# Scores of query tile 0: two 256-column products over both parts of the keys, and an addition on VectorE

## The chip, the cores and the metric

The kernel runs on one Trainium2 chip, on all 8 of its cores. Each core takes one of the 8 sequences of 512 tokens and works alone; nothing is exchanged. The metric is the device time in microseconds (us) of the slowest core. Inputs, outputs and the accuracy asked for are float32.

## What is computed

One transformer block with attention and feed-forward side by side. With `xn = layernorm(x)`:

```python
q = rope((xn @ Wq.T).reshape(B, T, H, Dh))   # T = 512, H = 16 heads, Dh = 128
k = rope((xn @ Wk.T).reshape(B, T, H, Dh))
v = (xn @ Wv.T).reshape(B, T, H, Dh)
scores = jnp.einsum('bthd,bshd->bhts', q, k) * scale
scores = jnp.where(causal, scores, -jnp.inf)
attn = jax.nn.softmax(scores, axis=-1)
y = jnp.einsum('bhts,bshd->bthd', attn, v).reshape(B, T, H * Dh)
out = x + y / 3.0 @ Wo.T + ffn(xn)           # silu(gate) * up, then down; 1408 wide
```

## The kernel before

**Numbers in two parts.** The matmuls work on operands of the type fp32r, and the kernel keeps float32 accuracy with two of them for each value. Every operand `a` of a product is split in a high part (ScalarE copies it to fp32r, index `HI` = 0) and a low part (VectorE or GpSimd subtracts: `a - high`, index `LO` = 1). A product `a b` is then three matmuls into one sum: low x high, high x high, high x low. Low x low is left out. Each matmul loads a 128x128 stationary operand (LDWEIGHTS, engine row PEld) and then streams up to 512 columns of the moving one.

**Heads.** The loop `for s in range(H)` runs over the 16 heads. For head s TensorE issues, in this order written out by hand: `scores(s)`, the q and k projections of head s+1 (`project`, L232), `transpose_probs(s)` (L548), one tile of the next group's values or of an output projection (L232), `attend(s)` (L566), and in groups 1 and 2 (heads 4 to 11) one more output tile. Then come four output tiles and the feed-forward part.

**Scores.** A head's queries are four tiles of 128 rows. Query tile i is stationary and meets the keys 0 to 128(i+1), so the four products are 512, 384, 256 and 128 columns wide. `SCORE_AT` places them in the three PSUM banks `p_sc[0..2]` (bank, first column, width) and `SCORE_ORDER` gives the order: tile 3 fills bank 0, tiles 2 and 0 share bank 1, tile 1 has bank 2. `scores` issues 12 matmuls at L536, three for each tile, and signals `score_done` once for each bank. Queries and keys lie in `qk`, shape [128, 2 (q, k), 2 (high, low), 512].

**Softmax.** VectorE takes the banks in `masked_max` (L995): one custom reduction for each tile adds the mask, scales, writes `probs` in SBUF and leaves the row's extreme in `neg_max` (each is followed by a short accumulator read). ScalarE runs `exps` (L746) tile by tile in the same `ORDER`, VectorE inverts the row sums two tiles at a time (`invert`, L1002), and GpSimd multiplies (`normalise`, L887), four instructions. `transpose_probs` waits for all four, then writes its ten 128x128 blocks back to the same three banks. `PROB_AT` gives key tile j the place of query tile 3-j, so the widths are again 512, 384, 128 and 256.

**Attend.** ScalarE (L754) and VectorE (L1016, helper `rest`) split each bank of the transposed probabilities, one instruction for a bank (`BANK_WIDTH`), and `attend` issues 12 matmuls into `p_y`, waiting for a bank's high part before its first and for its low part before the third.

**Queues.** ScalarE, VectorE and GpSimd each run a list in program order. VectorE's list for a head is: `masked_max(s)`, `invert` and `split_y`, `invert`, an output addition (L1040), splits of weights (L931), the rope of q and k of head s+1 (L1006, L1012), between them the splits of the probabilities, then the low parts of q and k (L1016). GpSimd has further weight splits (L872) and the sine products (L892). `scores(s+1)` waits for the low part of q and the high part of k at its start, and for the low part of k before its third matmul.

Of the kernel before, what the change touches and what calls it, by code (L numbers as in the profile page):

```python
# [11 lines left out]
ALU = mybir.AluOpType  # L12
# [7 lines left out]
P = 128  # L20
T = 512
# [13 lines left out]
SCALE = float(DH) ** 0.5 / DH  # L35
HI, LO = 0, 1

SCORE_AT = {3: (0, 0, 512), 2: (1, 0, 384), 0: (1, 384, 128), 1: (2, 0, 256)}  # L40
SCORE_ORDER = [[3], [2, 0], [1]]
ORDER = [i for tiles in SCORE_ORDER for i in tiles]
PROB_AT = {j: SCORE_AT[TT - 1 - j] for j in range(TT)}
BANK_WIDTH = [512, 512, 256]
BANK_START = [0, 512, 1024]
CAUSAL = sum(BANK_WIDTH)

C_COS, C_SIN = 0, T
# [187 lines left out]
def build(nc, x_dram, w_dram, ffns_dram, down_dram, const_dram, out):  # L236
    x_tiles = x_dram.rearrange("(t p) d -> t p d", p=P)
    out_tiles = out.rearrange("(t p) d -> t p d", p=P)
    with ExitStack() as ctx:
        def sb(name, shape, dt=F32):  # L240
            return ctx.enter_context(nc.sbuf_tensor(name, shape, dt))

        def ps(name):
            return ctx.enter_context(nc.psum_tensor(name, [P, 512], F32))

        def sem(name):
            return ctx.enter_context(nc.semaphore(name))
# [7 lines left out]
        qk = sb("qk", [P, 2, 2, T], F32R)  # L255
# [3 lines left out]
        mask = sb("mask", [P, T])  # L259
# [2 lines left out]
        sin = sb("sin", [2 * ROT, T])  # L262
        down_s = sb("down_s", [P, D])
        gu_s = sb("gu_s", [P, 2, J])
        neg_max = sb("neg_max", [P, TT])
        row_sum = sb("row_sum", [P, TT])
        inv_sum = sb("inv_sum", [P, TT])
# [26 lines left out]
        p_sc = [ps(f"p_sc{i}") for i in range(3)]  # L294
# [38 lines left out]
        qk_lo = [sem("q_lo"), sem("k_lo")]  # L333
        v_done, v_hi, v_lo = sem("v_done"), sem("v_hi"), sem("v_lo")
        score_done, max_done, exp_done = sem("score_done"), sem("max_done"), sem("exp_done")
        inv_done, prob_done = sem("inv_done"), sem("prob_done")
        pt_done, pt_hi, pt_lo = sem("pt_done"), sem("pt_hi"), sem("pt_lo")
        y_done, y_hi, y_lo = sem("y_done"), sem("y_hi"), sem("y_lo")
# [54 lines left out]
        def score_cols(i):  # L393
            bank, at, width = SCORE_AT[i]
            return slice(BANK_START[bank] + at, BANK_START[bank] + at + width)

# [41 lines left out]
        def _(pe):  # L438
# [88 lines left out]
            def scores(s):  # L527
                pe.wait_ge(qk_lo[0], s + 1)
                pe.wait_ge(qk_hi[1], s + 1)
                for bank, tiles in enumerate(SCORE_ORDER):  # L530
                    for i in tiles:
                        _, at, width = SCORE_AT[i]
                        for q_part, k_part in ((LO, HI), (HI, HI), (HI, LO)):
                            if k_part == LO:
                                pe.wait_ge(qk_lo[1], s + 1)
                            mm = pe.matmul(p_sc[bank][:, at:at + width], qk[:, 0, q_part, i * P:(i + 1) * P],  # L536
                                           qk[:, 1, k_part, 0:width], start=q_part == LO, stop=k_part == LO)
                    mm.then_inc(score_done, 1)

            def transpose_probs(s):  # L540
                pe.wait_ge(prob_done, TT * s + TT)
                for bank, tiles in enumerate(SCORE_ORDER):
                    for j in [TT - 1 - i for i in tiles]:
# [7 lines left out]
            def attend(s):  # L551
# [5 lines left out]
                first, last = TT - 1 - ORDER[0], TT - 1 - ORDER[-1]  # L557
                for bank, tiles in enumerate(SCORE_ORDER):
                    pe.wait_ge(pt_hi, 3 * s + bank + 1)
                    for j in [TT - 1 - i for i in tiles]:  # L560
                        _, at, width = PROB_AT[j]
                        cols = slice(BANK_START[bank] + at, BANK_START[bank] + at + width)
                        for v_part, p_part in ((LO, HI), (HI, HI), (HI, LO)):
# [103 lines left out]
            for s in range(H):  # L667
                g, t = divmod(s, HG)
                scores(s)
                if s < H - 1:  # L670
                    project(s + 1, 0)
                    project(s + 1, 1)
                else:


                    pe.wait_ge(const_set, 2)
                    count_low_parts(0)
                    project_out(g - 1, t, range(HG - 1))
                    pe.wait_ge(lo_counted, 1)
                    early_clear = pe.value_load(no_low[0:1, 0:1], min_val=0, max_val=1)  # L680
                    with pe.If(early_clear):
                        gate_up(0, False)
                    with pe.Else():
                        gate_up(0, True)
                transpose_probs(s)
                if g + 1 < G:
                    values(g + 1, t)
                elif s < H - 1:
                    project_out(g - 1, t)
                else:  # L690
                    project_out(g - 1, t, range(HG - 1, HG))
                attend(s)
                if 0 < g < G - 1:
                    project_out(g - 1, t)
# [26 lines left out]
        def _(act):  # L721
# [27 lines left out]
            def split_probs(s, banks):  # L749
                for bank in banks:  # L750
                    width = BANK_WIDTH[bank]
                    act.wait_ge(pt_done, 3 * s + bank + 1)
                    cols = slice(BANK_START[bank], BANK_START[bank] + width)
                    nc.scalar.activation(probs_t[:, HI, cols], p_sc[bank][:, 0:width], ACT.Copy).then_inc(pt_hi, 1)  # L754
# [173 lines left out]
        def _(dve):  # L928
# [57 lines left out]
            def masked_max(s):  # L986

                if s == 0:
                    dve.wait_ge(mask_set, 2)
                for bank, tiles in enumerate(SCORE_ORDER):  # L990
                    dve.wait_ge(score_done, 3 * s + bank + 1)
                    for i in tiles:
                        _, at, width = SCORE_AT[i]
                        r = ORDER.index(i)
                        nc.vector.tensor_tensor_reduce(  # L995
                            out=probs[:, score_cols(i)], in0=p_sc[bank][:, at:at + width],
                            in1=mask[:, T - width:], scale=-SCALE, scalar=3.0e38, op0=ALU.add, op1=ALU.min,
                            accum_out=neg_max[:, r:r + 1]).then_inc(max_done, 1)

            def invert(s, r):  # L1000
# [14 lines left out]
            def rest(to, bank, hi, signal):  # L1015
                nc.vector.tensor_tensor(to, bank, hi.bitcast(F32), ALU.subtract).then_inc(signal, 1)  # L1016
# [5 lines left out]
            def split_probs(s, banks):  # L1022
                for bank in banks:
                    width = BANK_WIDTH[bank]
                    dve.wait_ge(pt_hi, 3 * s + bank + 1)
                    cols = slice(BANK_START[bank], BANK_START[bank] + width)
                    rest(probs_t[:, LO, cols], p_sc[bank][:, 0:width], probs_t[:, HI, cols], pt_lo)
# [74 lines left out]
            for s in range(H):  # L1102
                g, t = divmod(s, HG)
                masked_max(s)
                if s == H - 1:
                    count_low_parts(0)
# [123 lines left out]
```

## Time and profile before

| | us |
|---|---|
| median of 3 runs | 333.84 (333.51 to 334.02) |
| the profiled execution | 333.92 |
| its span, slowest core (core 6) | 332.0 |
| spans of the other cores | 330.4 to 331.3 |
| TensorE matmul busy | 324.8 (98%) |
| VectorE, ScalarE, GpSimd busy | 216.6, 210.4, 173.4 |

The span runs from the first to the last instruction of the core; the profiled execution has 1.92 us around it. "Busy" of matmuls is a union of overlapping records: several matmuls are in flight at once, and a busy TensorE is not one at its peak. So the time of a matmul is read from the chain of work, where each piece lasts from the end of the matmul before it to its own end. The granted clock of TensorE is at 90% or more of full speed in all 40 slices, and its mean over a core's span is 0.996 to 1.000.

### The profile page before, as it was taken

The numbers are of one execution on the slowest core, as the hardware profiler recorded it, in microseconds if no ns is written. First come the engines' busy times: TensorE is split into PE (matmuls) and PEld (weight loads), VectorE is DVE, ScalarE is ACT, GpSimd is POOL, SyncE is SP. The second block draws the span as 40 slices with busy tenths as digits, with TensorE's granted clock in tenths as the row PEclk, the third lists the DMA queues.
The fourth block names the chain that finished last, engine by engine and source line by source line (L and its number), as shares of the span: only waits on it lengthen the run. The fifth ranks groups of instructions, "written<-read, shape, count | busy, mean of one in ns | idle before, by whom it ended". The sixth has DMA issues, their size and how long they took to land.

```text
span 332.0 us, 4903 instructions; the slowest of 8 cores (330.4 to 332.0 us)
## 1 busy us (share of the span) xinstructions
PE 324.8 (98%) x1655; PEld 277.0 (83%) x1655; DVE 216.6 (65%) x455; ACT 210.4 (63%) x457; POOL 173.4 (52%) x185
## 2 busy tenths in 40 slices
PE   8999999999999999999999999999999999999993
PEld 8788888888888888888888888888888878878882
DVE  3866858568666565758474646779899965652343
ACT  3567768679766564869464648698888757642320
POOL 3536655476865344496554545688977533310003
PEclk9999999999999999999999999999999999999999
DMA  7833321012730202135302021547556365100003
GB/s 184 237 87 95 99 64 46 19 63 76 179 104 22 67 0 65 32 95 158 97 0 65 6 59 22 126 120 181 131 128 173 85 189 186 32 2 0 0 2 130
DMA packets 15595, 28.42 MB, mean 86 GB/s; under 512 B 1872, under 2 KB 1872, under 8 KB 15568
## 3 DMA queue, kind: packets, MB, share of 16 engines
q1 hardware_dynamic: 15568, 28.07, 31.5%
q8 instruction: 16, 0.26, 0.3%
q14 instruction: 11, 0.09, 0.1%
HBM read 27.01 MB, written 1.05 MB: 85 GB/s over the span
## 4 chain that ended last, share of the span: by engine, by line
PE 84%; issue 11%; POOL 2%; DVE 1%; ACT 1%; POOLq 0%; ACTq 0%; DVEq 0%
PE p_v L232 14%; PE p_q L232 13%; PE p_k L232 13%; PE p_o L232 13%; PE p_sc L536 9%; PE p_y L566 9%; PE p_sc L548 5%; PE p_o L446 2%; PE p_y L232 1%; PE p_sc L232 1%; PE p_y L497 1%; PE p_v L497 1%; POOL w_ring L872 1%; POOL acc L924 1%; PE p_k L457 1%
## 5 line engine op out<-in xcount | busy, mean ns | idle before, releaser
L872 POOL TENSOR_TENSOR w_ring<-w_stage,w_ring 128x512 fp32r<-128x512 f32 x60 | 76.8, 1300 | 49.9 <-ACT w_ring L726 48.5
L892 POOL TENSOR_TENSOR swap<-swap,sin 64x512 f32<-64x512 f32 x32 | 41.6, 1301 | 29.7 <-ACT swap L736 29.7
L726 ACT ACTIVATE w_ring<-w_stage 128x512 fp32r<-128x512 f32 x84 | 48.5, 628 | 9.6 <-DMA w_stage<-in_w 9.4
L887 POOL TENSOR_SCALAR probs<-probs,inv_sum 128x512 f32<-128x512 f32 (+1 forms) x64 | 36.7, 592 | 29.0 <-DVE inv_sum L1002 29.0
L746 ACT ACTIVATE probs<-probs,neg_max 128x512 f32<-128x512 f32 (+1 forms) x64 | 35.2, 553 | 25.6 <-DVE neg_max L995 25.6
L232 PE MATMUL p_q<-xt,w_ring 128*128 128x512 f32 x204 | 49.5, 391 | 0.0
L232 PE MATMUL p_k<-xt,w_ring 128*128 128x512 f32 x204 | 49.2, 389 | 0.0
L995 DVE CUSTOM_DVE_ANT_0 probs<-p_sc,mask 128x512 f32<-128x512 f32 (+1 forms) x64 | 28.9, 489 | 29.9 <-PE p_sc L536 28.4
L232 PEld LDWEIGHTS p_k<-xt,w_ring 128*128 128x128 f32 x204 | 38.3, 188 | 7.9
L232 PEld LDWEIGHTS p_q<-xt,w_ring 128*128 128x128 f32 x204 | 37.3, 188 | 7.2
L232 PE MATMUL p_o<-w_ring,y 128*128 128x512 f32 x156 | 38.0, 392 | 0.0
L232 PE MATMUL p_v<-w_ring,xt 128*128 128x512 f32 x144 | 35.9, 398 | 0.0
L566 PEld LDWEIGHTS p_y<-probs_t,v 128*128 128x128 f32 x192 | 30.5, 189 | 3.6 <-DVE probs_t L1016 0.3
L536 PE MATMUL p_sc<-qk 128*128 128x512 f32 (+2 forms) x192 | 33.2, 322 | 0.0
L566 PE MATMUL p_y<-probs_t,v 128*128 128x512 f32 (+2 forms) x192 | 33.2, 322 | 0.0
L232 PEld LDWEIGHTS p_o<-w_ring,y 128*128 128x128 f32 x156 | 28.5, 188 | 5.5
L536 PEld LDWEIGHTS p_sc<-qk 128*128 128x128 f32 x192 | 30.1, 189 | 2.9 <-DVE qk L1016 0.3
L232 PEld LDWEIGHTS p_v<-w_ring,xt 128*128 128x128 f32 x144 | 26.2, 188 | 5.0
L1016 DVE TENSOR_TENSOR probs_t<-p_sc,probs_t 128x512 fp32r<-128x512 f32 (+1 forms) x48 | 27.0, 588 | 0.0
L754 ACT ACTIVATE probs_t<-p_sc 128x512 fp32r<-128x512 f32 (+1 forms) x48 | 23.5, 535 | 0.6 <-PE p_sc L548 0.2
L1006 DVE TENSOR_TENSOR p_q<-p_q,cos 64x512 f32<-64x512 f32 x16 | 11.1, 691 | 19.5 <-ACT swap L736 19.5
L931 DVE TENSOR_TENSOR w_ring<-w_stage,w_ring 128x512 fp32r<-128x512 f32 x24 | 23.4, 977 | 0.3 <-ACT w_ring L726 0.3
(141 smaller groups left out, 494.1 us busy)
## 6 DMA issues: line engine op xcount, KB each, us to landing
w_stage<-in_w SPq DMA_DIRECT2D x96, 256.0 KB, 3.1
acc<-in_x SPq DMA_DIRECT2D x4, 256.0 KB, 4.6
out<-acc SPq DMA_DIRECT2D x4, 256.0 KB, 2.8
mask<-in_w SPq DMA_DIRECT2D x1, 256.0 KB, 7.8
down_s<-in_down_s SPq DMA_DIRECT2D x1, 256.0 KB, 3.9
cos<-in_const SPq DMA_DIRECT2D x1, 128.0 KB, 7.4
sin<-in_const SPq DMA_DIRECT2D x1, 128.0 KB, 7.8
gu_s<-in_ffns SPq DMA_DIRECT2D x1, 11.0 KB, 3.9
```

The source lines that it names most:

```text
L232: mm = pe.matmul(out, w(a), x(b), start=start and i == 0, stop=stop and i == len(passes) - 1)
L536: mm = pe.matmul(p_sc[bank][:, at:at + width], qk[:, 0, q_part, i * P:(i + 1) * P], qk[:, 1, k_part, 0:width], start=q_part == LO, stop=k_ ...
L566: mm = pe.matmul(p_y[:, j * P:], v[:, g % 2, v_part, j, h * DH:(h + 1) * DH], probs_t[:, p_part, cols], start=j == first and v_part == LO, ...
L726: nc.scalar.activation(w_part(u, HI), staged(u), ACT.Copy).then_inc(w_hi, 1)
L746: nc.scalar.activation(probs[:, cols], probs[:, cols], ACT.Exp, bias=neg_max[:, r:r + 1], scale=-1.0, accum_out=row_sum[:, r:r + 1]).then_ ...
L754: nc.scalar.activation(probs_t[:, HI, cols], p_sc[bank][:, 0:width], ACT.Copy).then_inc(pt_hi, 1)
L872: nc.gpsimd.tensor_tensor(w_part(u, LO), staged(u), w_part(u, HI).bitcast(F32), ALU.subtract).then_inc(w_lo["pool"], 1)
L887: nc.gpsimd.tensor_scalar(probs[:, cols], probs[:, cols], inv_sum[:, r:r + 1], 1.0, ALU.mult, ALU.mult).then_inc(prob_done, 1)
L892: nc.gpsimd.tensor_tensor(swap[0:2 * ROT, c], swap[0:2 * ROT, c], sin[:], ALU.mult).then_inc(qk_sin[c], 1)
L931: nc.vector.tensor_tensor(w_part(u, LO), staged(u), w_part(u, HI).bitcast(F32), ALU.subtract).then_inc(w_lo["dve"], 1)
L995: nc.vector.tensor_tensor_reduce(out=probs[:, score_cols(i)], in0=p_sc[bank][:, at:at + width], in1=mask[:, T - width:], scale=-SCALE, sca ...
L1016: nc.vector.tensor_tensor(to, bank, hi.bitcast(F32), ALU.subtract).then_inc(signal, 1)
```

## The change

Query tile 0 gets two matmuls in place of three. The moving operand is `qk[:, 1, :, 0:P]`, the first 128 keys' high part and low part, 256 columns in two runs of 128. The stationary one is the queries' low part, then their high part, both into the same 256 columns of PSUM. The left half then holds `q k_high`, the right half `q k_low`; low x low is now included. VectorE adds the right half and the mask into a new SBUF buffer `key_low` (128x128), waits for that on a semaphore of its own, and its reduction takes `key_low` where it took the mask.

Since tile 0 now needs 256 columns of PSUM, it moves from bank 1 (beside the 384-wide tile 2) to bank 2 (beside the 256-wide tile 1). The order of tiles becomes 3, 2, 1, 0 in `scores`, `masked_max`, `exps`, `normalise`, `transpose_probs` and `attend`, and the splits of the probabilities become 512, 384 and 384 wide.

```diff
-SCORE_AT = {3: (0, 0, 512), 2: (1, 0, 384), 0: (1, 384, 128), 1: (2, 0, 256)}
-SCORE_ORDER = [[3], [2, 0], [1]]
+SCORE_AT = {3: (0, 0, 512), 2: (1, 0, 384), 1: (2, 0, 256), 0: (2, 256, 128)}
+SCORE_ORDER = [[3], [2], [1, 0]]
-BANK_WIDTH = [512, 512, 256]
-BANK_START = [0, 512, 1024]
+BANK_WIDTH = [512, 384, 384]
+BANK_START = [0, 512, 896]
...
+        key_low = sb("key_low", [P, P])
...
+        key_low_done = sem("key_low_done")
...
                     for i in tiles:
                         _, at, width = SCORE_AT[i]
+                        if i == 0:
+
+                            both = p_sc[bank][:, at:at + 2 * P].rearrange("p (part n) -> p part n", part=2)
+                            for q_part in (LO, HI):
+                                mm = pe.matmul(both, qk[:, 0, q_part, 0:P], qk[:, 1, :, 0:P],
+                                               start=q_part == LO, stop=q_part == HI)
+                            continue
                         for q_part, k_part in ((LO, HI), (HI, HI), (HI, LO)):
...
                         r = ORDER.index(i)
+                        added = mask[:, T - width:]
+                        if i == 0:
+                            nc.vector.tensor_tensor(key_low[:], p_sc[bank][:, at + P:at + 2 * P], added,
+                                                    ALU.add).then_inc(key_low_done, 1)
+                            dve.wait_ge(key_low_done, s + 1)
+                            added = key_low[:]
                         nc.vector.tensor_tensor_reduce(
                             out=probs[:, score_cols(i)], in0=p_sc[bank][:, at:at + width],
-                            in1=mask[:, T - width:], scale=-SCALE, scalar=3.0e38, op0=ALU.add, op1=ALU.min,
+                            in1=added, scale=-SCALE, scalar=3.0e38, op0=ALU.add, op1=ALU.min,
```

## Rows read from the trace of the kernel before

**Rows 1.** The page: share of the span by engine, and TensorE's granted clock.
```profile
PE 324.8 (98%) x1655; PEld 277.0 (83%) x1655; DVE 216.6 (65%) x455; ACT 210.4 (63%) x457; POOL 173.4 (52%) x185
...
PEclk9999999999999999999999999999999999999999
```

**Rows 2.** Waits: waiter, releaser, us in total, times, longest.
```profile
PEld p_y L566 <- DVE probs_t L1016: 0.3, 1, 0.3
PEld p_sc L536 <- DVE qk L1016: 0.3, 1, 0.3
```

**Rows 3.** Chain that ended last, head 7: start us, us, what.
```profile
144.29 1.90 PE p_sc L536 x12
146.18 2.75 PE p_q L232 x12
148.93 2.72 PE p_k L232 x12
151.66 1.09 PE p_sc L548 x10
152.75 2.75 PE p_v L232 x12
155.50 1.90 PE p_y L566 x12
157.40 2.75 PE p_o L232 x12
```

**Rows 4.** The same chain asked in windows so short that each answer is one matmul.
```profile
145.31 0.18 PE p_sc L536
145.49 0.07 PE p_sc L536
145.55 0.11 PE p_sc L536
145.66 0.10 PE p_sc L536
145.77 0.17 PE p_sc L536
145.94 0.12 PE p_sc L536
146.06 0.12 PE p_sc L536
```

**Rows 5.** VectorE's timeline, softmax of head 7: start us, us, what [idle before].
```profile
145.62 0.08 DVE L995 DVE_READ_ACCUMULATOR2_ANT neg_max<- 128x1 f32 x1
145.81 0.56 DVE L995 CUSTOM_DVE_ANT_0 probs<-p_sc,mask 128x384 f32<-128x384 f32 x1
...
146.29 0.29 DVE L995 CUSTOM_DVE_ANT_0 probs<-p_sc,mask 128x128 f32<-128x128 f32 x1
...
146.50 0.42 DVE L995 CUSTOM_DVE_ANT_0 probs<-p_sc,mask 128x256 f32<-128x256 f32 x1
146.85 0.08 DVE L995 DVE_READ_ACCUMULATOR2_ANT neg_max<- 128x1 f32 x1
147.19 0.17 DVE L1002 RECIPROCAL inv_sum<-row_sum 128x2 f32<-128x2 f32 x1 [0.26 <-ACT probs L746]
```

**Rows 6.** L1016 by shape: count, min/median/max ns, first and last start.
```profile
L1016 DVE TENSOR_TENSOR probs_t<-p_sc,probs_t x48: 402/672/693, 37.5 to 257.6; 128x512 fp32r<-128x512 f32 x32, 128x256 fp32r<-128x256 f32 x16
```

**Rows 7.** ScalarE's timeline, last exponential of head 7, and GpSimd's four products.
```profile
147.45 0.50 ACT L746 ACTIVATE probs<-probs,neg_max 128x256 f32<-128x256 f32 x1
...
147.45 2.57 POOL L887 TENSOR_SCALAR probs<-probs,inv_sum 128x512 f32<-128x512 f32 x4 [0.23 <-DVE inv_sum L1002]
```

**Rows 8.** VectorE's timeline in head 14, where its list is fullest.
```profile
236.54 0.08 DVE L995 DVE_READ_ACCUMULATOR2_ANT neg_max<- 128x1 f32 x1
236.97 0.17 DVE L1002 RECIPROCAL inv_sum<-row_sum 128x2 f32<-128x2 f32 x1 [0.35 <-ACT probs L746]
```

**Rows 9.** Head 4: the chain in attend, and the wait ahead of it on ScalarE.
```profile
91.81 1.03 PE p_y L566 x5
92.83 0.01 issue
92.84 1.13 PE p_y L566 x7
...
88.19 0.63 ACT L726 ACTIVATE w_ring<-w_stage 128x512 fp32r<-128x512 f32 x1 [1.07 <-DMA w_stage<-in_w]
```

## Prediction

> **What bounds the kernel now.** I read the page first. TensorE is busy for 324.8 of 332.0 us and its granted clock is at the upper level, 2.4 GHz, throughout (9 in every slice, 9 being 90% or more); no other engine is above 65% [rows 1]. A busy share alone does not say that TensorE sets the pace, so the table of waits comes second: within the 16 heads it holds two waits of TensorE for another engine, 0.3 us each [rows 2]. Third, the chain that ended last: through a head it is TensorE from end to end, piece after piece with no hole [rows 3]. So the heads are paid for in matmul slots, and anything on another engine is free until it makes TensorE wait.
>
> What is a slot worth? The projections stream 12 matmuls of 512 columns in 2.72 us [rows 3], 0.227 us each, or 0.443 ns for a column. By that, 384 columns would be 0.170 us, 256 would be 0.113 and 128 would be 0.057. The fourth view splits the chain into single matmuls. In the order of issue they are the last 384-wide one (0.18), three of 128 columns (0.07, 0.11, 0.10) and three of 256 (0.17, 0.12, 0.12) [rows 4]. The wide ones agree with the column price. The narrow ones do not: after the first, they end 0.11 and 0.10 apart, and the first 256-wide one takes 0.17 where the next two take 0.12. The reading is that each matmul brings a stationary load, and loads follow each other no faster than about one in 0.11 us. Behind a matmul of 384 columns the load is hidden. Behind a narrow one it is not, and the delay lands one place later: the first narrow one looks cheap, and the first wide one after them pays (0.17 - 0.12 = 0.05). Charged where it is caused, every 128-wide matmul costs about 0.11 us, nearly as much as one of 256.
>
> **TensorE, scores.** Removed are three slots of 128 columns, added are two of 256. From the end of the last 384-wide matmul to the end of the last 256-wide one the six take 0.07 + 0.11 + 0.10 + 0.17 + 0.12 + 0.12 = 0.69 us [rows 4]. After the change there are five, all 256 wide. The first follows a 384-wide one with its load hidden, so I take 0.12 for each, the value of the two undisturbed rows [rows 4]: 0.60 us. The saving is 0.09 us in a head and 16 x 0.09 = 1.44 us in all. Bounds: the column price of 0.113 for each gives 0.57 and 1.9 us saved. The other end is a price above 0.12 because the moving operand is now two runs of 128 columns 2 KB apart; no matmul of before reads so. If each of the two cost as much as a 384-wide one (0.17), the five would take 0.70 and nothing would be saved. I take 0.12, since the streamed columns, the output columns and the load are those of its row.
>
> The rule that speaks against this change stands in the Trainium skill, "TensorE: Matmul & The Clock Gate", section "Back-to-back issue gap": an isolated matmul takes N/2.4 + 2.5 ns. By it three of 128 columns are 167 ns and two of 256 are 218 ns, and the edit would cost 0.05 us a head, 0.8 us in all. The same section says that a stream of load and matmul pairs is set by both; the trace, with 0.11 for a narrow slot, agrees with that second sentence, at its own number.
>
> **TensorE, transposes and attend.** The ten transposes stay, each of the same width, and only their split over banks 1 and 2 changes (4 and 2 become 3 and 3). In attend the 12 matmuls keep their widths, but the order 512, 384, 128, 256 becomes 512, 384, 256, 128. Attend took 1.90 us as scores did [rows 3]. Ending with the narrow ones makes attend itself look 0.05 us shorter in the chain, and by the reading above the first 512-wide matmul behind it then takes 0.28 in place of 0.23, since its load is late. I count zero.
>
> **VectorE.** Added in each head: one addition of 128 columns out of PSUM, and a wait for it. The nearest row is the subtraction of a PSUM bank, 0.402 us for 256 columns and 0.672 for 512 [rows 6], so 1.05 ns for a column and, as an estimate from these two, 0.27 for 128; the bounds are 0.2 and 0.4. Normally the next instruction begins about 0.08 before the one before it has ended (146.29 + 0.29 against 146.50) [rows 5]; a waiting one can't, so the addition and its wait delay the list by about 0.31 us. Queued behind the wait are the reduction of tile 0, both inversions, and all the rest of the head's list.
>
> Against that stands an earlier start. Bank 1 now has three matmuls fewer in it. Tile 2's reduction began at 145.81 although VectorE was ready at 145.62 [rows 5]; it can now begin there and end its stage at 146.10. Bank 2 is complete at about 146.09, so tile 1 starts at 146.13 and hands over at 146.48, the addition ends at 146.75, tile 0's reduction runs from 146.79 to its accumulator read at 147.00, ending 147.08. Before, that was 146.93 [rows 5]. The list is 0.15 us later, and the next thing in it, the first inversion, starts at 147.19 after a wait of 0.26 for ScalarE. That wait hides it. In head 14, where VectorE has hardly another hole, the same wait is 0.35 [rows 8].
>
> Who needs tile 0's result? ScalarE's fourth exponential, which started at 147.45 [rows 7]; the same four widths lie ahead of it or in it, so it starts some 0.1 later with 128 columns and ends when the 256-wide one did. It wants the extreme at 147.08, and has 0.4 us to spare. GpSimd's four products take 2.57 us from 147.45 and end at 150.02 [rows 7], before the transposes at 151.66 [rows 3], a cover of 1.6 us. Should this cover be gone, up to 0.31 us a head would show. Cost in the forecast: zero. The splits of bank 1 and 2 hold 384 + 384 columns where they held 512 + 256: the same sum, with bank 1's low part 0.13 us earlier.
>
> **Two heads with a stall of their own.** In head 4 attend takes 1.03 + 1.13 us in place of 1.90 [rows 9], a stall of 0.27, at the end of a chain that begins with a DMA that ScalarE waited 1.07 us for [rows 9]. That chain doesn't move with TensorE, so the 0.09 saved in front of it comes back as stall; but the piece waited for is bank 1's low part, 0.13 earlier. I count this at zero too, and likewise the wait of scores for the low part of k in head 15 [rows 2], whose cause is VectorE's list after the k projection, with no scores in between.
>
> **Sum.** The profiled execution took 333.92 us (332.0 of span and 1.92 around it), the median of the runs is 333.84. 333.92 - 1.44 = 332.48, so I forecast 332.5.
>
> **Rivals.**
> (a) Attend gains as well. If the delay of a load is swallowed by the 512-wide matmul that follows, attend is 0.05 us shorter in each head: another 0.8, 331.7 us. For it: the 0.17 slot disappears from attend's order. Against it: that slot is just this delay being paid at the first wide matmul [rows 4].
> (b) Slower, by columns. If the three narrow slots' apparent excess isn't caused by the loads but by what stands around them, the streamed columns decide: 384 become 512 a head, 128 x 0.443 ns = 0.057 us, 16 times, +0.9, 334.8 us. It decides once a 128-wide slot is worth less than 0.08, two thirds of 0.12. The 0.07 of the first speaks for it, the 0.11 and 0.10 behind it against.
> (c) The two-run operand is slow. A slot of 0.17 gives 333.9 (no gain), one of 0.23, like 512 columns, gives 2 x 0.11 - 0.09 = +0.13 a head and 336.0 us. Nothing in the trace speaks for it or can exclude it.
> (d) The gain is eaten by a new wait: VectorE's 0.31 us in the heads without a second output tile (heads 0 to 3 and 12 to 15), where lists are fullest, or GpSimd's chain in the heads with many weight splits. Eight heads at 0.15 give back 1.2 us: 333.7. The waits of 0.26 and 0.35 speak against it.
>
> **How the numbers follow.** Forecast 0.62; (a) 0.12; (b) 0.06; (c) 0.08, half of it near no change; (d) 0.12. About 0.2%, 0.7 us, is what a measurement of this kernel can tell from no change. Faster by more than that: forecast and (a), and a little of (c) and (d): 0.76. Within: 0.14. Slower: (b) and half of (c): 0.10. The range runs from (a) with a little of the column bound, 331.4, to (d) and a run's scatter, 333.8; (b) and the slow half of (c) are left out.
>
> **What would show it.** In the changed kernel: scores at L536 about 1.80 us a head in the chain, with five pieces of 0.12 at its end; a head like head 7 shorter by 0.09; attend about 1.85 and the 512-wide piece behind it 0.28 (forecast) or 0.23 (rival a); the two new matmuls at 0.12 (against b and c); tile 2's reduction starting right behind tile 3's accumulator read; an addition of some 0.27 us with a gap of about 0.04 behind it; the first inversion still waiting for ScalarE, by about 0.1; no new waits of TensorE. The forecast is wrong if one of the new matmuls takes 0.17 or more, or if the table of waits has p_sc or p_y waiting for VectorE in more than two heads.

## The result and the profile after

| | before | after |
|---|---|---|
| median of 15 runs each, us | 333.79 | 333.16 |
| ratio | 1 | 0.9979 (95%: 0.9973 to 0.9986) |
| the profiled execution, and its span on the slowest core | 333.92, 332.0 | 333.19, 331.3 |
| the 16 heads, median of 8 cores | 230.53 | 229.56 |

The change gains 0.63 us, 0.21%. The forecast was 332.5, a gain of 1.34 against the median before it; about half of that came. The last row of the table is read from the chain of work of each core, from the start of the first scores to the end of the last attend: 0.97 us was gained there. The prediction gave 0.76 to a gain of more than 0.7 us and 0.14 to a time within 0.7 us of no change; the measured 0.63 lies in the second band, although 15 runs of each kernel, with an interval that ends at 0.9986, do tell it from no change.

The page of the kernel after, to be read beside [rows 1]: TensorE's busy time is 2.1 us less and VectorE's 2.8 more, with a granted clock of 0.995 to 0.999 in the cores' means, the upper level of 2.4 GHz as before. The last slice, in which TensorE stops, is the only one below 90%. (The page before is that of core 6 and this one that of core 5, the slowest of each execution.)

```profile
PE 322.7 (97%) x1639; PEld 274.8 (83%) x1639; DVE 219.4 (66%) x471; ACT 210.3 (63%) x457; POOL 173.2 (52%) x185
...
PEclk9999999999999999999999999999999999999998
```

The chain that ended last, head 7 of the kernel after (start us, us, what), beside [rows 3]. L545 holds the matmuls of tiles 3, 2 and 1, L539 the two new ones, L557 the transposes, L575 attend:

```profile
144.30 1.57 PE p_sc L545 x9
145.87 0.23 PE p_sc L539 x2
146.10 2.75 PE p_q L232 x12
...
155.42 1.85 PE p_y L575 x12
157.27 2.79 PE p_o L232 x12
```

Scores take 1.57 + 0.23 = 1.80 us where they took 1.90. Attend is 0.05 shorter and the output tile behind it 0.04 longer. The head lasts 0.1 us less. The same chain asked for single matmuls, beside [rows 4]:

```profile
145.32 0.18 PE p_sc L545
145.50 0.13 PE p_sc L545
145.63 0.12 PE p_sc L545
145.75 0.12 PE p_sc L545
145.87 0.12 PE p_sc L539
145.99 0.12 PE p_sc L539
...
157.27 0.28 PE p_o L232
157.55 0.23 PE p_o L232
```

The five slots behind the last 384-wide one hold 0.61 us where six held 0.69. The operand in two runs costs what one of 256 columns in one run costs: 0.12. And the first 512-wide matmul behind attend, which now ends with the narrow products, takes 0.28 where the next takes 0.23.

VectorE's timeline of the same head (start us, us, what), beside [rows 5], with the addition at L1006. The head begins at 144.29 in the one trace and 144.30 in the other, so the times can be laid side by side:

```profile
145.63 0.55 DVE L1010 CUSTOM_DVE_ANT_0 probs<-p_sc,mask 128x384 f32<-128x384 f32 x1
...
146.14 0.42 DVE L1010 CUSTOM_DVE_ANT_0 probs<-p_sc,mask 128x256 f32<-128x256 f32 x1
...
146.49 0.29 DVE L1006 TENSOR_TENSOR key_low<-p_sc,mask 128x128 f32<-128x128 f32 x1
146.81 0.29 DVE L1010 CUSTOM_DVE_ANT_0 probs<-p_sc,key_low 128x128 f32<-128x128 f32 x1
147.03 0.08 DVE L1010 DVE_READ_ACCUMULATOR2_ANT neg_max<- 128x1 f32 x1
147.20 0.17 DVE L1017 RECIPROCAL inv_sum<-row_sum 128x2 f32<-128x2 f32 x1
```

Tile 2's reduction starts right behind tile 3's, the addition fills the place that this frees, and the inversion starts when it did. So far the profile follows the plan. The table of waits has the rest (waiter, releaser, us in total, times, longest):

```profile
PEld p_sc L557 <- POOL probs L896: 0.6, 1, 0.6
```

This row belongs to the longest wait of TensorE in the heads, and no such row stood in the table before, which is that of core 6 (another core, 5, had one of 0.4, in head 0). It is head 4, and in all eight cores the transposes of that head are late; the chain runs over GpSimd:

```profile
83.97 1.25 POOL w_ring L881
85.22 3.02 POOL probs L896 x4
...
88.29 1.31 PE p_sc L557 x10
...
92.37 1.85 PE p_y L575 x12
```

TensorE waits for GpSimd's four products before the transposes. Counting the wait, the ten transposes last 1.50 us there in place of 1.09: from the end of the k projection they are done 0.41 late. The stall of attend in this head [rows 9] is gone (1.85), but it had existed in two of the eight cores only.

### The profile page after: what moved, and what is told of

Same layout as the page of the kernel before. It is cut to its first block, busy times and chain, and to the rows that moved or that the text cites. A ratio compares the mean times of both kernels' runs of the same rounds, so it can differ in the third digit from the quotient of the medians.

```text
span 331.3 us, 4887 instructions; the slowest of 8 cores (329.7 to 331.3 us)
## 1 busy us (share of the span) xinstructions
PE 322.7 (97%) x1639; PEld 274.8 (83%) x1639; DVE 219.4 (66%) x471; ACT 210.3 (63%) x457; POOL 173.2 (52%) x185
## 4 chain that ended last, share of the span: by engine, by line
PE 78%; issue 11%; POOL 5%; DMA 2%; ACT 1%; DVE 1%; POOLq 0%; SPq 0%; ACTq 0%; DVEq 0%
PE p_o L232 13%; PE p_v L232 13%; PE p_q L232 13%; PE p_k L232 13%; PE p_y L575 8%; PE p_sc L545 7%; PE p_sc L557 5%; POOL w_ring L881 2%; DMA w_stage<-in_w 2%; PE p_y L232 1%; PE p_sc L539 1%; POOL probs L896 1%; PE p_sc L232 1%; PE p_y L499 1%; PE p_v L499 1%
## 5 line engine op out<-in xcount | busy, mean ns | idle before, releaser
L232 PE MATMUL p_q<-xt,w_ring 128*128 128x512 f32 x204 | 49.6, 391 | 0.0
L232 PE MATMUL p_k<-xt,w_ring 128*128 128x512 f32 x204 | 49.2, 389 | 0.0
L232 PEld LDWEIGHTS p_k<-xt,w_ring 128*128 128x128 f32 x204 | 38.3, 188 | 7.9
L1010 DVE CUSTOM_DVE_ANT_0 probs<-p_sc,mask 128x512 f32<-128x512 f32 (+2 forms) x48 | 24.7, 556 | 28.8 <-PE p_sc L545 28.8
L232 PEld LDWEIGHTS p_q<-xt,w_ring 128*128 128x128 f32 x204 | 37.2, 188 | 7.2
L232 PE MATMUL p_o<-w_ring,y 128*128 128x512 f32 x156 | 38.4, 395 | 0.0
L232 PE MATMUL p_v<-w_ring,xt 128*128 128x512 f32 x144 | 36.0, 398 | 0.0
L575 PEld LDWEIGHTS p_y<-probs_t,v 128*128 128x128 f32 x192 | 31.0, 188 | 3.3 <-DVE probs_t L1031 0.2
L232 PEld LDWEIGHTS p_o<-w_ring,y 128*128 128x128 f32 x156 | 28.4, 188 | 5.3
L575 PE MATMUL p_y<-probs_t,v 128*128 128x512 f32 (+2 forms) x192 | 32.3, 318 | 0.0
L232 PEld LDWEIGHTS p_v<-w_ring,xt 128*128 128x128 f32 x144 | 26.1, 188 | 5.1
L545 PE MATMUL p_sc<-qk 128*128 128x512 f32 (+2 forms) x144 | 28.4, 341 | 0.0
L545 PEld LDWEIGHTS p_sc<-qk 128*128 128x128 f32 x144 | 24.8, 188 | 2.9 <-DVE qk L1031 0.3
L1031 DVE TENSOR_TENSOR probs_t<-p_sc,probs_t 128x384 fp32r<-128x384 f32 (+1 forms) x48 | 27.0, 589 | 0.0
L763 ACT ACTIVATE probs_t<-p_sc 128x384 fp32r<-128x384 f32 (+1 forms) x48 | 23.5, 535 | 0.6 <-PE p_sc L557 0.2
```

The lines of the kernel that those rows point to most:

```text
L232: mm = pe.matmul(out, w(a), x(b), start=start and i == 0, stop=stop and i == len(passes) - 1)
L575: mm = pe.matmul(p_y[:, j * P:], v[:, g % 2, v_part, j, h * DH:(h + 1) * DH], probs_t[:, p_part, cols], start=j == first and v_part == LO, ...
L1010: nc.vector.tensor_tensor_reduce(out=probs[:, score_cols(i)], in0=p_sc[bank][:, at:at + width], in1=added, scale=-SCALE, scalar=3.0e38, op ...
```

## Experiments

All times are beside runs of the kernel before on the same chip. "Heads" is the stretch defined above, the median of 8 cores. The ratio and its interval are estimated from the single runs, so they need not be the quotient of the two medians beside them (e2_no_add: 333.03 / 333.85 is 0.9975). e4_narrow, e7_head0, e8_tile1 and r_pool have 5 to 7 runs, the others 10 to 13. Differences of 0.2 us in time between two kernels are at the edge of what these runs can tell; the heads repeat better, to 0.02 us between two profiles of one kernel.

| kernel | time, us | before on that chip | ratio (95%) | heads, us |
|---|---|---|---|---|
| e1_layout | 333.71 | 333.85 | 0.9989 (0.9978 to 0.9999) | 230.30 |
| e2_no_add | 333.03 | 333.85 | 0.9984 (0.9973 to 0.9996) | 229.55 |
| e3_pool_order | 332.72 | 333.85 | 0.9966 (0.9955 to 0.9978) | 229.15 |
| e4_narrow | 332.69 | 333.85 | 0.9968 (0.9957 to 0.9980) | 229.18 |
| e5_add_twice | 333.37 | 333.95 | 0.9987 (0.9977 to 0.9996) | 229.85 |
| e6_later_split | 333.51 | 333.95 | 0.9986 (0.9977 to 0.9995) | 229.3 to 231.3 |
| e7_head0 | 332.79 | 333.95 | 0.9965 (0.9951 to 0.9979) | 229.27 |
| e8_tile1 | 336.44 | 333.95 | 1.0078 (1.0058 to 1.0099) | 232.53 |
| r_before | 333.83 | 333.74 | 1.0006 (0.9993 to 1.0018) | 230.52 |
| r_after | 333.17 | 333.74 | 0.9985 (0.9975 to 0.9994) | 229.55 |
| r_pool | 332.49 | 333.74 | 0.9962 (0.9950 to 0.9975) | 229.13 |
| e9_one_run | 333.07 | 333.74 | 0.9974 (0.9965 to 0.9984) | 229.53 |

### The reordering alone

```diff
-                        if i == 0:
-
-                            both = p_sc[bank][:, at:at + 2 * P].rearrange("p (part n) -> p part n", part=2)
-                            for q_part in (LO, HI):
-                                mm = pe.matmul(both, qk[:, 0, q_part, 0:P], qk[:, 1, :, 0:P],
-                                               start=q_part == LO, stop=q_part == HI)
-                            continue
...
-                            nc.vector.tensor_tensor(key_low[:], p_sc[bank][:, at + P:at + 2 * P], added,
-                                                    ALU.add).then_inc(key_low_done, 1)
-                            dve.wait_ge(key_low_done, s + 1)
-                            added = key_low[:]
```

> The changed kernel's banks and order of tiles (3, 2, 1, 0), but tile 0 by the three 128-wide products of before, and no addition on VectorE. This is the reordering alone. Theory (a load every 0.11 us, narrow slots cost 0.11 wherever they stand): scores and attend both end with three narrow slots and look 0.04 to 0.05 us shorter, and the 512-wide matmul behind each takes 0.28 in place of 0.23; nothing is gained on TensorE, the time is that of before, 333.8 us within 0.2, unless the stall of head 4 changes. Rival (the reordering is what gains): a head is shorter by 0.09 or more and the time is near 332.9.

The head has this chain:

```profile
125.24 1.85 PE p_y L568 x12
127.09 2.79 PE p_o L232 x12
129.88 1.85 PE p_sc L538 x12
131.73 2.79 PE p_q L232 x12
```

Scores and attend look 0.05 shorter each, and the piece behind each is 0.04 longer. The heads together are 0.23 us shorter than before's, 0.014 each on average, and the time is 0.14 less. So the narrow slots cost the same wherever they stand, and the first wide matmul behind them pays. Most of the gain is not in the order. Of the 0.23, 0.09 is in head 15 alone (11.70 us in place of 11.79), and about 0.05 of that is only moved out of the measured stretch: the output tile behind the last attend takes 2.80 in place of 2.75.

Head 4, which has GpSimd's new order of products here but TensorE as late as before, doesn't wait: its transposes take 1.09 in all cores. GpSimd and VectorE's weight split in it, core 4:

```profile
84.50 2.50 POOL L889 TENSOR_SCALAR probs<-probs,inv_sum 128x512 f32<-128x512 f32 x4
86.65 0.89 DVE L933 TENSOR_TENSOR w_ring<-w_stage,w_ring 128x512 fp32r<-128x512 f32 x1
```

The four products take 2.50 us; the fourth, of 128 columns, 0.37. This is taken up again below.

### What the addition costs

First without it (the product of tile 0 with the keys' low part is left out of the scores):

```diff
-                            nc.vector.tensor_tensor(key_low[:], p_sc[bank][:, at + P:at + 2 * P], added,
-                                                    ALU.add).then_inc(key_low_done, 1)
-                            dve.wait_ge(key_low_done, s + 1)
-                            added = key_low[:]
```

> The changed kernel without VectorE's addition and its wait; the scores of tile 0 leave out the product with the keys' low part (the 256 columns are still computed). Theory (the addition is hidden, the lost part of the gain is the new wait of the transposes for GpSimd in head 4, which comes from TensorE being early): the same time as the changed kernel, 333.2 within 0.2, and the ten transposes of head 4 still take 1.50 us in place of 1.09. Rival (the addition's 0.3 us is what eats the gain): 332.7 or less, and the transposes of head 4 back at 1.09.

Heads of 229.55 against 229.56 us, and head 4's transposes as late as with the addition:

```profile
85.59 2.99 POOL probs L896 x4
...
88.63 1.31 PE p_sc L557 x10
```

The addition costs TensorE nothing that shows, and it isn't what makes GpSimd late. Then with two of them:

```diff
+                            for n in range(2):
                                 nc.vector.tensor_tensor(key_low[:], p_sc[bank][:, at + P:at + 2 * P], added,
                                                         ALU.add).then_inc(key_low_done, 1)
-                            dve.wait_ge(key_low_done, s + 1)
+                                dve.wait_ge(key_low_done, 2 * s + n + 1)
```

> The changed kernel with VectorE's addition and its wait done twice in each head. One addition left 0.09 us of wait ahead of the first inversion in head 7 (147.11 to 147.20); the second makes the list some 0.32 us longer, so the inversions come 0.2 us later. Theory (the addition lies beside TensorE's work): no head but 14 and 15 feels it, the time is that of the changed kernel plus 0 to 0.3 us, 333.2 to 333.5. Rival (VectorE's list sets the pace of a head): 0.23 to 0.32 us for each of 16 heads, 336.8 or more.

The time is 0.2 us above the changed kernel's, the heads 0.28. In head 7 nothing shows in the chain. The whole 0.28 is in head 15, where TensorE's list waits for a flag that VectorE sets behind `masked_max`: eight matmuls at L232 take 2.11 us in place of 1.83.

```profile
250.47 2.11 PE p_q L232 x8
```

Sixteen heads at 0.3 us would have been 4.8, so VectorE's list does not set the pace of a head. In head 7 one addition leaves 0.09 of the 0.26 us of wait before the first inversion (147.11 to 147.20 above). The second one makes the inversion late, and the cover behind it still keeps that from TensorE. In head 15 there is no cover left for a second one.

### What a narrow slot costs

Tile 0's two products at 128 columns, over the keys' high part alone (the low part is left out):

```diff
-                                mm = pe.matmul(both, qk[:, 0, q_part, 0:P], qk[:, 1, :, 0:P],
+                                mm = pe.matmul(p_sc[bank][:, at:at + P], qk[:, 0, q_part, 0:P], qk[:, 1, HI, 0:P],
```

> As e2_no_add, but tile 0's two products are 128 columns wide (keys' high part alone; the product with the low part is left out altogether): 256 columns fewer streamed in a head. Theory of loads: a slot of 128 costs 0.11 and one of 256 0.12, so the head is shorter than e2_no_add's by 0.01 to 0.02 and the time by 0.1 to 0.3 us: 332.9 to 333.1. Rival of columns: 256 x 0.443 ns = 0.113 us a head, 1.8 us in all: 331.4.

```profile
145.47 0.17 PE p_sc L537 x2
145.64 2.78 PE p_q L232 x12
```

The pair takes 0.17 in place of 0.23 and the projection behind it 2.78 in place of 2.75: with 256 columns fewer a head is 0.02 to 0.03 us shorter, and the heads together 0.37, not 1.8. The forecast of this run was a little low: 0.01 to 0.02 a head and 332.9 to 333.1, where 332.69 was measured. Half of the columns save 0.01 to 0.015 us in a slot. That agrees with 0.11 for a narrow slot and 0.12 for one of 256 and rules out the price by columns, 0.057 a slot. That this floor is the stationary load is a reading: every matmul here brings its own load, and no run takes the load away and leaves the matmul, so a cost of another kind that each pair of load and matmul has would look the same. Then the same edit on tile 1, where the slots are not narrow to begin with:

```diff
+                        if i == 1:
+                            both = p_sc[bank][:, 0:4 * P].rearrange("p (part n) -> p part n", part=2)
+                            for q_part in (LO, HI):
+                                mm = pe.matmul(both, qk[:, 0, q_part, P:2 * P], qk[:, 1, :, 0:2 * P],
+                                               start=q_part == LO, stop=q_part == HI)
+                            continue
```

> The kernel before with the same edit made to query tile 1 and not to tile 0: two products of 512 columns over the keys' high and low part in place of three of 256, and a 256-wide addition on VectorE. Tile 0 keeps its three 128-wide products in bank 1. Theory (a slot costs the greater of 0.11 and 0.443 ns a column): 3 x 0.12 become 2 x 0.227, +0.09 us a head, 16 x 0.09 = +1.5: 335.3 us. Rival (fewer matmuls are better whatever their width): 333.8 or less.

```profile
146.67 1.48 PE p_sc L544 x9
148.15 0.53 PE p_sc L538 x2
148.68 2.76 PE p_q L232 x12
```

Scores take 2.01 us in place of 1.90, the heads 2.0 more, the time 2.5 more. The theory's sign and reason hold; its +1.5 was too small. The pair has 0.53, of which 0.05 is the delay behind the narrow slots of tile 0, so each takes about 0.24 against 0.23 for a projection. Two slots with an excess of about 0.013 in 16 heads make 0.4 us, most of the difference between 1.5 and the 2.0 of the heads; where the excess comes from is not explained. The other 0.5 us of the 2.5 lies outside the heads.

Last, one run of 256 columns as the moving operand, of the high part alone:

```diff
-                                mm = pe.matmul(both, qk[:, 0, q_part, 0:P], qk[:, 1, :, 0:P],
+                                mm = pe.matmul(p_sc[bank][:, at:at + 2 * P], qk[:, 0, q_part, 0:P], qk[:, 1, HI, 0:2 * P],
```

> As e2_no_add, but the moving operand of tile 0's two products is one run of 256 columns of the keys' high part in place of two runs of 128; what they compute is of no use and the product with the keys' low part is left out. Theory (two runs cost nothing): the pair takes 0.23 us as before this edit, time as e2_no_add, 333.0 within 0.2. Rival (each run has a price): the pair is shorter by 0.02 or more, 0.3 us in all.

```profile
145.47 0.23 PE p_sc L539 x2
```

The pair stays at 0.23 and the time, 333.07, at that of e2_no_add, 333.03. At this width two runs have no price.

### Why head 4 waits for GpSimd

GpSimd's part of head 4, in the kernel before (core 6) and after (core 5), with VectorE's weight split beside it. Kernel before, timelines:

```profile
84.98 2.48 POOL L887 TENSOR_SCALAR probs<-probs,inv_sum 128x512 f32<-128x512 f32 x4
87.43 1.70 POOL L892 TENSOR_TENSOR swap<-swap,sin 64x512 f32<-64x512 f32 x1
...
87.16 0.85 DVE L931 TENSOR_TENSOR w_ring<-w_stage,w_ring 128x512 fp32r<-128x512 f32 x1
```

Kernel after, timelines; the last row is the fourth product alone:

```profile
85.18 3.05 POOL L896 TENSOR_SCALAR probs<-probs,inv_sum 128x512 f32<-128x512 f32 x4
88.20 1.26 POOL L901 TENSOR_TENSOR swap<-swap,sin 64x512 f32<-64x512 f32 x1
...
87.28 0.72 DVE L940 TENSOR_TENSOR w_ring<-w_stage,w_ring 128x512 fp32r<-128x512 f32 x1
...
87.32 0.91 POOL L896 TENSOR_SCALAR probs<-probs,inv_sum 128x128 f32<-128x128 f32 x1
```

Before, the fourth product, of 256 columns, ran from 87.0 and the split began at 87.16, behind it; then the split took 0.85 and the sine product that GpSimd started beside it 1.70 in place of 1.27. After, the split begins at 87.28, 0.04 ahead of the fourth product. Now the product is the one that is stretched, to 0.91 us from the 0.37 that a 128-wide one takes undisturbed, and the sine product, at 1.26, is not. Here the later of the two is the one that pays. The split follows the projection of q and so TensorE, which is 0.09 us earlier; GpSimd's chain started before the scores and isn't. The order of the products adds to it: the third is now the 256-wide one, so the fourth starts 0.1 later. Both shifts are needed. With the order alone (e1_layout, above: the fourth product starts at 86.63, with 0.37 of the four's 2.50 us left, and the split at 86.65) or with the early TensorE alone (e3_pool_order, below) no core is late in head 4. With both, all eight are, in the profile after, in r_after and in e2_no_add, e4_narrow, e5_add_twice and e9_one_run. The lost time moved from a product that has room onto one that TensorE waits for.

Two ways to undo the meeting. The first swaps GpSimd's last two products:

```diff
-                for r, i in enumerate(ORDER):
-                    if r % 2 == 0:
-                        pool.wait_ge(inv_done, 2 * s + r // 2 + 1)
+                for n, (r, i) in enumerate([(0, 3), (1, 2), (3, 0), (2, 1)]):
+                    if n % 2 == 0:
+                        pool.wait_ge(inv_done, 2 * s + n // 2 + 1)
```

> The changed kernel with one thing swapped: GpSimd multiplies tile 0 (128 columns) before tile 1 (256), as before the change. Theory (in head 4 GpSimd's fourth product starts 0.02 us after VectorE's weight split and is stretched from 0.37 to 0.91 us by running beside it; with the short one third, the fourth starts some 0.1 us earlier, ahead of the split, and isn't stretched): the four products of head 4 take 2.55 us in place of 3.1, its transposes 1.09 in place of 1.50, and the time is 0.4 us less, 332.8. Rival (any overlap with the split stretches the product): still 3.0 us or more, the time 333.2.

Timelines of head 4, core 0:

```profile
84.54 2.50 POOL L896 TENSOR_SCALAR probs<-probs,inv_sum 128x512 f32<-128x512 f32 x4
87.01 3.03 POOL L901 TENSOR_TENSOR swap<-swap,sin 64x512 f32<-64x512 f32 x2
...
86.64 0.94 DVE L940 TENSOR_TENSOR w_ring<-w_stage,w_ring 128x512 fp32r<-128x512 f32 x1
```

The four products are back at 2.50 us, the stretch is back on the split and the sine product, the transposes at 1.09 in all cores, the heads at 229.15 and the time at 332.72. The fourth product, of 256 columns, starts at 86.6 and the split at 86.64. The second moves VectorE's split, with GpSimd's order as in the changed kernel:

```diff
-                    split_units(3 * s + A)
+                    if s != HG:
+                        split_units(3 * s + A)
                     rope(0, s + 1)
+                    if s == HG:
+                        split_units(3 * s + A)
```

> The changed kernel with one step of VectorE's list moved, in head 4 alone: the weight split between the two halves of the rope of q now comes behind the second. GpSimd's order of tiles stays 3, 2, 1, 0. Theory (the two engines' overlap is what stretches GpSimd's fourth product): no split runs beside it, it takes 0.37 in place of 0.9 us, the transposes of head 4 take 1.09, and the time is 0.4 below the changed kernel, 332.7 to 332.8, as with GpSimd's order swapped. Rival (GpSimd's chain is late for another reason): 333.2, transposes 1.50. A new wait further on in head 4, since the split delays the rest of the list by up to 0.6 us, would give part of it back.

Again the products take 2.50 and the transposes 1.09, so it is the meeting that makes them late, and the rival, another reason for GpSimd's chain, is out. But the time is 333.51, not the 332.7 to 332.8 that was forecast. The split now runs beside the other sine product, and the eight cores fall into two groups. GpSimd's sine product and VectorE's split in core 1, then in core 5:

```profile
88.46 1.51 POOL L901 TENSOR_TENSOR swap<-swap,sin 64x512 f32<-64x512 f32 x1 [0.47 <-ACT swap L745]
88.70 1.82 DVE L940 TENSOR_TENSOR w_ring<-w_stage,w_ring 128x512 fp32r<-128x512 f32 x1
...
88.12 2.05 POOL L901 TENSOR_TENSOR swap<-swap,sin 64x512 f32<-64x512 f32 x1 [0.48 <-ACT swap L745]
88.35 0.68 DVE L940 TENSOR_TENSOR w_ring<-w_stage,w_ring 128x512 fp32r<-128x512 f32 x1
```

In all eight, by the profile, the sine product starts 0.22 to 0.27 us ahead of the split. In four (0, 1, 6 and 7) the split is stretched to 1.82, in the other four the sine product to 2.05 to 2.08 and the split not at all. So the order of the starts doesn't say which of two neighbours pays; what does here is open. Where the split is long, the rope of k and the low parts of the probabilities come so late that attend loses 1.0 us. The chain of such a core, core 1:

```profile
88.78 1.25 DVE w_ring L940
...
90.45 0.68 DVE p_k L1021
91.13 0.59 DVE probs_t L1031
...
92.33 0.47 DVE probs_t L1031
```

In the other four cores the heads take 229.3 to 229.5. The time is that of the slowest core, and so of the first group. The same meeting stretches products in head 0, which is why one core or another also waits there:

```diff
-                    for u in first[4:]:
-                        split_w(u)
...
                     times_cos(0, s + 1)
+                    if s == 0:
+                        for u in first[4:]:
+                            split_w(u)
```

> As e3_pool_order, and in head 0 VectorE's two weight splits come behind the cosine product of q, so that they do not run beside GpSimd's third and fourth product (0.88 and 0.90 us there in place of 0.37 and 0.48). One or two cores had a wait of 0.2 to 0.75 us of head 0's transposes for GpSimd. Theory: that wait goes in every core, the four products take 2.1 in place of 3.07 us; since the slowest core of a run is not always one of these, the time gains 0 to 0.3 us on e3_pool_order: 332.4 to 332.7. Rival: the splits are needed where they stand, TensorE waits in head 0 or 1 and the time is above 332.9.

No core waits in head 0's transposes any more, but now all eight wait 0.1 us or more in the scores of head 1, and the heads are 0.1 longer than with GpSimd's order alone (229.27 against 229.15). The time is 332.79, above the 332.4 to 332.7 of the forecast: no gain. The rival, that TensorE then waits in head 1, came in part.

### Side by side on one chip

> The kernel before, unchanged, as one more profile on the same chip as the two behind it. In single profiles the changed kernel's heads (from the first scores to the end of the last attend) were 0.97 us shorter in the median core and its device time 0.63 us. Theory: the difference of 0.3 us is scatter of what lies outside the heads (start, output transfers), and the medians of start and tail agree with those of the changed kernel within 0.3 us here. Rival: the changed kernel always has a later start or a longer tail by 0.3 us.

> The changed kernel again, on the same chip: 0.6 to 0.7 us below before; heads 229.6 us, head 4's transposes 1.50 in every core, start and tail as in the entry ahead of this one (theory) or 0.3 us longer (rival).

> The changed kernel with GpSimd's tile 0 ahead of tile 1 again, beside both on one chip: 0.4 us below the changed kernel and 1.1 below before; heads 229.1 us, head 4's transposes 1.09 in every core.

The three times are 333.83, 333.17 and 332.49. The changed kernel with GpSimd's two products swapped is the fastest of the study, 0.38% below before. Its heads are 1.39 us shorter than before's, in this pair of profiles as in the first. It lies 0.68 us below r_after, where 0.4 was expected and the heads differ by 0.42; with five runs of it, the rest is not to be read.

The stretch from the last matmul's end to the end of the span, median of 8 cores, was 4.8 us in both profiles of before, 5.3 and 5.1 in those of the changed kernel, 5.3 and 5.2 with the products swapped, but 4.3 in e1_layout and 4.6 in e6_later_split, where the code behind the heads is the same. The mean span over cores and runs is 331.1 before, 330.4 after and 330.0 with the swap, so about 0.3 us of what the heads gain does not arrive. Most of it lies in this last stretch, in which the output goes out. On one chip it was 0.3 us longer after the change, which is the size that the rival named and the limit that the theory allowed. But its length doesn't go with the time of the heads: e8_tile1, with the longest heads of all, has 5.2, and e2_no_add, with the heads of the changed kernel, 4.7. What sets it stays open.

## Why the prediction was right and wrong

**What bounds the kernel: right.** TensorE's slots paid, and another engine showed in the heads only where TensorE waited for it.

**The slots of scores: right.** 0.61 us for the five against 0.60 forecast, 1.80 for scores as said. e4_narrow and e8_tile1 bear out the price list, and e3_pool_order shows 1.39 in the heads where 1.44 was forecast. That these two are so near is in part luck: 0.23 of the 1.39 came with the order alone (e1_layout), which the forecast put at nothing. From e1_layout to e3_pool_order, with the slots alone changed on TensorE, the heads lose 1.15, and a head in the middle goes from 15.85 to 15.76 us, the 0.09 of the forecast. Head 15, whose scores wait for the low part of k [rows 2], was counted with the other fifteen and gained nothing: 11.79 us before, 11.80 after. By the isolated gap N/2.4 + 2.5 ns, in the Trainium skill's page "TensorE: Matmul & The Clock Gate", section "Back-to-back issue gap", this change would have lost 0.8 us, an estimate from the page's figure. That load and matmul set the spacing together, which the same section says of a stream of such pairs, is what the runs agree with, at 0.11 us for a narrow slot of fp32r operands.

**Attend at zero: right.** 1.85 and 0.28 in place of 1.90 and 0.23, and e1_layout gains 0.014 a head from both reorderings. Rival (a) is out: the first 512-wide matmul behind attend takes 0.28. So are (b) and (c): the two new matmuls take 0.12 each.

**VectorE: right.** The addition took 0.29 us with a gap of 0.03, for 0.27 and 0.04; its start at 146.49 and the inversion at 147.20 were forecast to 0.01. e2_no_add shows no cost in the heads.

**GpSimd's cover: wrong, and this is the step that failed.** "GpSimd's four products take 2.57 us from 147.45 and end at 150.02 [rows 7], before the transposes at 151.66 [rows 3], a cover of 1.6 us" was read in head 7 and taken for all, and the cost was put at zero. In head 4 the four products ended at 87.46 and the k projection, by the chain, at 87.96: the cover was 0.5 us, behind a list of weight splits that TensorE doesn't move. The working also held the products' length fixed, and it isn't: VectorE's split came 0.09 us earlier and the fourth product 0.1 later, and that made the product 0.54 us longer. The cost of 0.41 us in each core is the larger part of the miss. Rival (d) named GpSimd's chain "in the heads with many weight splits" and priced it at 1.2 in eight heads; it came in one, and by a product that grew longer, which (d) did not say. Its argument against itself, the waits of 0.26 and 0.35, is about VectorE's list and says nothing of GpSimd's.

**Head 4's stall of its own: wrong in kind.** It was read from the slowest core and counted as the kernel's; six of eight cores didn't have it. The forecast's zero for it hid the real event of that head.

**The sum.** 1.39 in the heads, less 0.41 in head 4, is 0.98, and 0.97 was measured there. Another 0.3 is lost outside the heads, which no step foresaw and no run here settles.

## What to carry to other kernels

Where each matmul brings its own stationary operand, price it by the greater of a floor read from the trace (here 0.11 us) and its columns, and charge the delay where it is caused: a narrow matmul looks cheap in the trace, and the first wide one behind it pays. Here, making two products of 256 columns out of three of 128 gained 0.09 us a head, and two of 512 out of three of 256 lost 0.13. When TensorE gets faster, check the cover in the head where the other engines' lists are fullest, in several cores, and look for pairs of VectorE and GpSimd instructions that will now start in the other order.

## What the runs showed of the hardware that was not expected

Where a VectorE subtraction of two SBUF operands and a GpSimd instruction overlapped, one of them or both got longer: a 128-wide product from 0.37 to 0.91 us when the subtraction had begun 0.04 us before it, and a sine product of 512 columns from 1.27 to 1.70 when it started behind the subtraction. In head 4 of these two kernels the later one was stretched most, and less than 0.1 us decided which that was. It is no rule: in e6_later_split the sine product started first in every core, and in four of them it alone was stretched, to 2.05, while in the other four the subtraction behind it went from 0.68 to 1.82. And a moving operand in two runs 2 KB apart cost nothing at 2 x 128 columns. At 2 x 256 each matmul took about 0.24 us in place of 0.23; no run shows whether the two runs are the cause.
